# Splitting nine fp32 weight pieces of the first FFN into high and low fp32r parts, with the next layer's pieces loaded later

## The diff under test

Of the first FFN's pieces, 2 to 10 are now split like the last FFN's: ScalarE copies the raw piece to an fp32r high part, GpSimd subtracts it for the low part, and the normed stream is split once too. gate_up of these pieces is six fp32r matmuls in place of two fp32 ones. A table says at which step each split is issued. Five of the last FFN's nine splits stay in the first FFN, the other four go into steps 2 to 5 of the last FFN, and the low parts of five down pieces go behind them. Since the parts of a first-layer piece fill both places, the raw pieces 2 to 8 of the last FFN are loaded only after the matmuls that read those places.

```diff
@@ -95,7 +95,13 @@
 
 DOWN_SPLITS = [(1, j) for j in range(NP[1])]
 
-SPLIT_LAG, EARLY_DOWNS, DOWN_SLOTS = 2, 4, (7, 11, 15, 20)
+EARLY_DOWNS, DOWN_SLOTS = 4, (7, 11, 15, 20)
+
+FIRST_SPLITS = tuple(range(2, NP[0]))
+SPLIT_AT = {0: [(0, 2)], 1: [(0, 3)], 2: [(0, 4)], 3: [(0, 5)], 4: [(1, 0)], 5: [(1, 1)], 6: [(0, 6)], 8: [(0, 7)],
+            9: [(1, 2)], 11: [(1, 3)], 13: [(0, 8)], 15: [(0, 9), (0, 10)], 19: [(1, 4)]}
+LATE_SPLITS = {2: 5, 3: 6, 4: 7, 5: 8}
+LATE_DOWNS = {5: (4,), 6: (5, 6), 7: (7, 8)}
 
 SCAN_STEP = 3
 DOWN_PLACES = 6
@@ -157,8 +163,9 @@
         for h in range(NH):
             slots.setdefault(k + h, []).extend([("half_decay", (NQ + p, h)), ("half_scan", (NQ + p, h))])
         slots.setdefault(k + 2, []).append(("cmul", NQ + p))
-    for j in range(NP[1]):
-        slots.setdefault(TOKENS[0] * j + SPLIT_LAG, []).extend([("hi", (1, j)), ("lo", (1, j))])
+    for k, pieces in SPLIT_AT.items():
+        for piece in pieces:
+            slots.setdefault(k, []).extend([("hi", piece), ("lo", piece)])
     for j in range(EARLY_DOWNS):
         slots.setdefault(DOWN_SLOTS[j], []).extend([("down_hi", (1, j)), ("down_lo", (1, j))])
 
@@ -189,6 +196,8 @@
                 o.append(("x_first", 0))
             if k == 0:
                 o.append(("logits", y))
+                if y == 0:
+                    o.append(("x_split", 0))
             if k < n:
                 o.append(("tanh", i))
             turn(turned[:1])
@@ -226,8 +235,11 @@
                 o.extend(slots.get(k, []))
                 if k == n - 1:
                     o.append(("acc_sum", 1))
-            elif EARLY_DOWNS <= k + 1 < NP[1]:
-                o.extend([("down_hi", (1, k + 1)), ("down_lo", (1, k + 1))])
+            else:
+                if k in LATE_SPLITS:
+                    o.extend([("hi", (1, LATE_SPLITS[k])), ("lo", (1, LATE_SPLITS[k]))])
+                for j in LATE_DOWNS.get(k, ()):
+                    o.extend([("down_hi", (1, j)), ("down_lo", (1, j))])
 
     ffn(0)
     o.extend([("own", 1), ("z_own", 1), ("gate", 1), ("turn_y", 1), ("renorm", 1), ("turn_x", 1), ("x_parts", 1)])
@@ -303,8 +315,8 @@
 
 
         xn_next = sb("xn_next", [P, NH, L])
-        xn_hi = sb("xn_hi", [P, NH, OWN], F32R)
-        xn_lo = sb("xn_lo", [P, NH, OWN], F32R)
+        xn_hi = sb("xn_hi", [P, NH, L], F32R)
+        xn_lo = sb("xn_lo", [P, NH, L], F32R)
         cw = [sb(f"cw{y}", [P, NH, EXPERTS[y] + 1]) for y in range(2)]
         lg = sb("lg", [P, NH, 32])
         r_a = sb("r_a", [P, NH, NS])
@@ -606,7 +622,7 @@
                 raw(0, j)
             for j in range(NP[0]):
                 down(0, j)
-            for j in range(EARLY_PLACES):
+            for j in range(FIRST_SPLITS[0]):
                 raw(1, j)
 
             sp.wait_ge(u_ready, 2 * NH)
@@ -616,10 +632,11 @@
             sp.wait_ge(skip_ready, 2)
             for j in range(EARLY_PLACES, NP[0]):
                 raw(0, j)
-            for j in range(EARLY_PLACES, NP[1]):
-                raw(1, j)
             for j in range(NP[1]):
-
+                if j + FIRST_SPLITS[0] < NP[1]:
+
+                    sp.wait_ge(gu_psum, NH * (j + FIRST_SPLITS[0] + 1))
+                    raw(1, j + FIRST_SPLITS[0])
                 sp.wait_ge(down_done, NH * (j + 1))
                 down(1, j)
 
@@ -637,6 +654,12 @@
             for y in range(2):
                 ins = nc.gpsimd.memset(cw[y][:, :, EXPERTS[y]:EXPERTS[y] + 1], 0.5)
             ins.then_inc(const_set, 1)
+
+            def first_lo(j):
+
+                pool.wait_ge(first_hi_done, FIRST_SPLITS.index(j) + 1)
+                nc.gpsimd.tensor_tensor(wide_hl[:, j, 1], wide_raw[:, j, 1], wide_hl[:, j, 0].bitcast(F32),
+                                        ALU.subtract).then_inc(first_lo_done, 1)
 
             def lo(j):
 
@@ -706,8 +729,14 @@
                     softplus_rest(pool, nc.gpsimd, arg)
                 elif what == "skip":
                     weigh_u(arg)
+                elif what == "x_split":
+                    pool.wait_ge(x_hi_ready, 1)
+                    nc.gpsimd.tensor_tensor(xn_lo[:], xn_next[:], xn_hi[:].bitcast(F32), ALU.subtract).then_inc(x_lo_ready, 1)
                 elif what == "lo":
-                    lo(arg[1])
+                    if arg[0]:
+                        lo(arg[1])
+                    else:
+                        first_lo(arg[1])
                 elif what == "down_lo":
                     low_down(*arg)
                 elif what == "renorm":
@@ -721,6 +750,11 @@
         def _(act):
             def copy(to, src):
                 return nc.scalar.activation(to, src, ACT.Identity)
+
+            def first_hi(j):
+
+                act.wait_ge(raw_s[0][j], 16)
+                copy(wide_hl[:, j, 0], wide_raw[:, j, 1]).then_inc(first_hi_done, 1)
 
             def hi(j):
 
@@ -837,8 +871,14 @@
                     decays(arg)
                 elif what == "half_decay":
                     half_decays(*arg)
+                elif what == "x_split":
+                    act.wait_ge(xn_next_ready, NH)
+                    copy(xn_hi[:], xn_next[:]).then_inc(x_hi_ready, 1)
                 elif what == "hi":
-                    hi(arg[1])
+                    if arg[0]:
+                        hi(arg[1])
+                    else:
+                        first_hi(arg[1])
                 elif what == "down_hi":
                     high_down(*arg)
                 elif what == "prep":
@@ -1044,18 +1084,23 @@
                     y, j, t = FFN[arg]
                     toks = slice(t * P, (t + 1) * P)
                     wait(pe, hid_done, gu_before(arg) + 1)
-                    if y == 0:
+                    if y == 0 and j not in FIRST_SPLITS:
                         if j == 0:
                             pe.wait_ge(xn_next_ready, t + 1)
                         pe.wait_ge(raw_s[0][j], 16)
                         prods = [(xn_next[:, d, toks], wide_raw[:, j, 1, d * 2 * PIECE:(d + 1) * 2 * PIECE])
                                  for d in range(NH)]
                     else:
-                        if j == 0:
-                            pe.wait_ge(xn_hi_ready, 1)
-                        pe.wait_ge(wide_lo_done, j + 1)
-                        prods = [(xn[:, d], wide_hl[:, j, w, d * 2 * PIECE:(d + 1) * 2 * PIECE])
-                                 for xn, w in ((xn_hi, 1), (xn_hi, 0), (xn_lo, 1)) for d in range(NH)]
+                        if y == 0:
+                            pe.wait_ge(x_lo_ready, 1)
+                            pe.wait_ge(first_lo_done, FIRST_SPLITS.index(j) + 1)
+                        else:
+                            if j == 0:
+                                pe.wait_ge(xn_hi_ready, 1)
+                            pe.wait_ge(wide_lo_done, j + 1)
+
+                        prods = [(xn[:, d, toks], wide_hl[:, j, w, d * 2 * PIECE:(d + 1) * 2 * PIECE])
+                                 for xn, w in ((xn_hi, y), (xn_hi, 1 - y), (xn_lo, y)) for d in range(NH)]
                     for i, (xn, w) in enumerate(prods):
                         if y and j == 0 and i == 2 * NH:
                             pe.wait_ge(xn_lo_ready, 1)
@@ -1493,7 +1538,7 @@
                 elif what == "x_parts":
                     if arg:
                         dve.wait_ge(xn_hi_ready, 1)
-                        nc.vector.tensor_tensor(xn_lo[:], turned(0), xn_hi[:].bitcast(F32),
+                        nc.vector.tensor_tensor(xn_lo[:, :, 0:OWN], turned(0), xn_hi[:, :, 0:OWN].bitcast(F32),
                                                 ALU.subtract).then_inc(xn_lo_ready, 1)
                     else:
                         split_b(1, 2)
```

More of the change, by code:

```diff
@@ L444, in build @@
         cw_ready = sem("cw_ready")
+        x_hi_ready = sem("x_hi_ready")
+        x_lo_ready = sem("x_lo_ready")
+        first_hi_done = sem("first_hi_done")
+        first_lo_done = sem("first_lo_done")
         wide_hi_done = sem("wide_hi_done")
```

## What the kernel has to compute

```python
x = x + tanh(g_xattn[0]) * L0_xattn(ctx, layernorm(x))      # scan over 256 tokens, 16 states
x = x + tanh(g_ffn[0])   * L0_ffn(layernorm(x))             # 14 experts of 176, shared 352, top 2
x = x + tanh(g_xattn[1]) * L1_xattn(ctx, layernorm(x))      # scan again
x = x + tanh(g_ffn[1])   * L1_ffn(layernorm(x))             # 16 experts of 128, shared 256, top 2

def ffn(xf):                                # xf: [tokens, 256], dense over the experts
    g = silu(einsum('td,efd->etf', xf, wg)) # gate
    u = einsum('td,efd->etf', xf, wu)       # up
    o = einsum('etf,edf->etd', g * u, wd)   # down
    return einsum('etd,te->td', o, combine) + silu(xf @ sg.T) * (xf @ su.T) @ sd.T
```

## Baseline

| stretch, us | what runs | PE | DVE | ACT | POOL | PEclk |
|---|---|---|---|---|---|---|
| whole span | | 86% | 81% | 58% | 52% | |
| 65 to 75 | first FFN begins | 7.40 | 9.72 | 5.44 | 2.12 | 0.83 |
| 75 to 85 | first FFN and scan | 10.00 | 9.40 | 7.21 | 7.55 | 1.00 |
| 95 to 105 | the same | 10.00 | 9.74 | 7.84 | 9.02 | 1.00 |
| 105 to 115 | the same | 10.00 | 9.48 | 7.20 | 8.94 | 1.00 |
| 115 to 125 | end of the first FFN | 10.00 | 5.70 | 4.17 | 6.35 | 1.00 |
| 125 to 135 | second layer's gate and norms | 9.43 | 6.15 | 2.54 | 1.25 | 1.00 |
| 135 to 145 | last FFN | 10.00 | 8.21 | 4.63 | 3.79 | 1.00 |
| 145 to 157 | last FFN, end | 8.99 | 5.66 | 4.05 | 2.65 | 1.00 |

### One profiled run, no edit

The page is one execution under the profiler, slowest core; times in us unless marked ns, Lnnn a source line. Parts: engine busy times, 40 slices in busy tenths (PEclk is TensorE's granted clock), DMA queues, the critical chain, the costliest instruction groups (busy, mean ns, idle before and its releaser), DMA issues.

```text
span 156.9 us, 2124 instructions; the slowest of 8 cores (154.9 to 156.9 us)
## 1 busy us (share of the span) xinstructions
PE 135.6 (86%) x544; PEld 82.3 (52%) x544; DVE 127.4 (81%) x299; ACT 90.4 (58%) x205; POOL 81.0 (52%) x67
## 2 busy tenths in 40 slices
PE   6495667996698499759999999999999998999992
PEld 2263333432245254435556556556656744888892
DVE  0885999999997859999999999999973893678652
ACT  3248999889690125147668678677644431264540
POOL 3003157767684610504489989979978111036410
PEclk9958555899999999987999999999999999999999
DMA  5799999994000049972012023022022000000000
GB/s 144 167 309 335 330 282 323 325 337 182 0 0 0 0 159 299 326 257 96 2 67 71 4 67 67 0 67 67 4 67 67 2 0 0 0 4 2 0 0 33
DMA packets 7355, 17.50 MB, mean 112 GB/s; under 512 B 1072, under 2 KB 1840, under 8 KB 7344
## 3 DMA queue, kind: packets, MB, share of 16 engines
q1 hardware_dynamic: 7200, 17.24, 36.1%
q10 hardware_dynamic: 144, 0.13, 0.3%
HBM read 17.24 MB, written 0.13 MB: 111 GB/s over the span
## 4 chain that ended last, share of the span: by engine, by line
PE 66%; DVE 12%; ACT 7%; issue 5%; POOL 4%; DMA 4%; SPq 1%; DVEq 0%; POOLq 0%; ACTq 0%
PE ps_gu L1062 29%; PE ps_out L1092 16%; PE ps_out L982 4%; PE ps_t L1074 4%; DMA ctx_t<-ctx_in 4%; DVE state L1461 3%; POOL state L580 3%; PE ps_out L977 2%; ACT ps_decay L824 2%; PE ps_b L941 2%; PE ps_b L1062 2%; DVE cw L1416 1%; PE ps_b L957 1%; PE ps_out L968 1%; PE ps_x L924 1%
## 5 line engine op out<-in xcount | busy, mean ns | idle before, releaser
L1062 PE MATMUL ps_gu<-wide_raw,xn_next 128*128 128x512 f32 x88 | 43.3, 618 | 0.0
L644 POOL TENSOR_TENSOR wide_hl<-wide_raw,wide_hl 128x1024 fp32r<-128x1024 f32 x9 | 21.2, 2360 | 20.1 <-ACT wide_hl L723 20.1
L902 ACT ACTIVATE th<-ps_gu 128x256 f32<-128x256 f32 x29 | 11.1, 383 | 24.1 <-PE ps_gu L1062 24.1
L1062 PEld LDWEIGHTS ps_gu<-wide_raw,xn_next 128*128 128x128 f32 x88 | 16.3, 196 | 12.1 <-issue 11.6
L1092 PE MATMUL ps_out<-down_w,hid_t 128*128 128x256 f32 x88 | 22.5, 382 | 0.0
L580 POOL TENSOR_TENSOR state<-state,c_now 128x1024 f32<-128x1024 f32 (+1 forms) x9 | 17.9, 1995 | 7.9 <-DVE state L1461 7.9
L1473 DVE TENSOR_TENSOR_SCAN state<-ps_x,state 128x512 f32<-128x512 f32 x16 | 19.6, 1223 | 0.6
L1434 DVE SCALAR_TENSOR_TENSOR hid<-ps_gu,cw,th 128x128 f32<-128x128 f32 (+11 forms) x63 | 18.3, 335 | 0.9
L651 POOL TENSOR_TENSOR down_lo<-down_w,down_hi 128x512 fp32r<-128x512 f32 x9 | 11.5, 1282 | 13.0 <-ACT down_hi L723 13.0
L809 ACT ACTIVATE ps_x<-delta,a_neg 128x255 f32<-128x255 f32 x32 | 14.0, 473 | 5.3 <-DVE delta L1150 3.7
L1515 DVE SCALAR_TENSOR_TENSOR th<-th,ps_gu 128x256 f32<-128x256 f32 x29 | 11.9, 410 | 5.3 <-ACT th L902 5.1
(11 more groups left out here) (191 smaller groups left out, 240.7 us busy)
## 6 DMA issues: line engine op xcount, KB each, us to landing
wide_raw<-wide_in SPq DMA_DIRECT2D x20, 512.0 KB, 11.1
down_w<-down_in SPq DMA_DIRECT2D x20, 256.0 KB, 12.2
pack<-pack_in SPq DMA_DIRECT2D x2, 273.0 KB, 6.3
conv_w<-conv_in SPq DMA_DIRECT2D x2, 133.0 KB, 3.8
x<-x_in SPq DMA_DIRECT2D x1, 256.0 KB, 3.3
ctx_t<-ctx_in ACTq DMA_DIRECT2D x1, 129.5 KB, 2.8
ctx_t<-ctx_in SPq DMA_DIRECT2D x1, 129.5 KB, 5.5
out<-x_own SPq DMA_DIRECT2D x1, 128.0 KB, 1.9
```

Source lines behind the costliest of these rows:

```text
L644: nc.gpsimd.tensor_tensor(wide_hl[:, j, 0], wide_raw[:, j, 0], wide_hl[:, j, 1].bitcast(F32), ALU.subtract).then_inc(wide_lo_done, 1)
L1062: mm = pe.matmul(gu_bank(arg)[:], xn, w, start=(i == 0), stop=(i == len(prods) - 1))
```

## Expected

The prediction took TensorE and VectorE as near their limits during the scan, TensorE alone setting its end. Gain 3.1 us less helper costs of 0.8 us gave 2.3 us net, 156.6 us, range 153.8 to 159.4 us.

## Timing with the edit

Change in run time: +3.2%.

The changed kernel took 164.4 us, the median of 4 runs (163.95 to 165.25), against 158.84 us (158.63 to 159.88) for the kernel before beside it: a ratio of 1.032, with an interval of 1.027 to 1.038. It became slower by 5.6 us.

The account below looks back on a forecast made before the run.

Parts of the forecast that it names:

- GpSimd's added work: First FFN: five more splits give GpSimd 11.8 us, making it full; its queue counted within the 0.8 us cost.
- VectorE and TensorE are both close to their limits: During the scan: TensorE busy throughout 75 to 125 us, VectorE 9.4 to 9.7 of every 10 us up to 115.
- the prediction's 0.21 us: First FFN's gate_up: TensorE's saving per split step, 1.97 us in fp32 against 1.76 us split; 3.8 us over 18 steps.
- 3.1 us were forecast: Whole gain in the first FFN: 0.8 us of tanh waits beside the scan and 2.3 us at its end.
- The gain at the end of the first FFN: After the scan: TensorE gets ahead, so 2.3 of the 3.7 us of VectorE's waits for the last two tanhs go.
- ScalarE's two high parts in a row: First FFN, step 15: ScalarE makes both ahead of the next decay; counted within a 0.3 us cost.
- A queue of low parts behind the four late splits: Last FFN: four splits take 9.4 us of GpSimd, the down pieces' low parts queue behind them; cost 0.5 us.
- The other side named in the prediction: ScalarE's high parts hold decays at some six steps, last low parts end late: 159.5 to 163 us; slower by over 1%, 0.13.

## Looking back

### Why the prediction was wrong

The forecast was 156.6 us, faster by 2.3 us; the measured time is 164.4 us, slower by 5.6 us.

**The main cause: GpSimd's long subtractions held VectorE's small router operations.** The change puts three subtractions of 2.35 us each, the low parts of three pieces, into the stretch in which VectorE ranks the experts (the router: from VectorE's copy of the first FFN's logits to its silu of step 2). The low part of the normed stream, 1.27 us, ends just ahead of it. There VectorE works from SBUF to SBUF, and three operations of 0.17 to 0.19 us took 2.28, 2.15 and 1.57 us. The stretch went from 7.52 to 10.81 us. With just these four subtractions left out it took 5.47 us, and the undisturbed cores spanned 153.8 to 156.1 us where the cores of the changed kernel had spanned 160.6 to 162.2 us. In the kernel before, three such subtractions added to that stretch, and nothing else, made it 12.20 us.

The Trainium skill states under "SBUF — State Buffer", in the section on SBUF's two separate sides, that VectorE and GpSimd share a pair of ports that is locked for a whole instruction, taken by a VectorE operation in a two-port mode, or by one with two SBUF inputs if the GpSimd operation reads SBUF. For operations with two inputs and with one the runs agree: beside a subtraction, two-input operations of 0.19 us took up to 2.28 us and one-input reductions 0.17 us; beside memsets, which read nothing, two-input operations took 0.19 us. A cast with one input was held as well, by subtractions and by memsets (1.57 and 1.76 us); in which mode it ran, no run here shows.

**The step that failed first: GpSimd's added work was taken as a queue only.** The prediction counted 11.8 us of extra GpSimd work, priced GpSimd's and ScalarE's queues at 0.3 us in the first FFN and 0.5 us in the last, and put what a running subtraction does to VectorE at nothing, without a reason; the runs showed 3.29 us in the router in its place. The trace of before held the answer: the last router operation, `cw<-r_e,mask`, on 28 elements, took 2.23 us, where its neighbour took 0.19, because the one subtraction that then ran beside the router began at 62.46 us. That is 2.05 us of the 7.52, which the kernel before already paid.

**The claim that VectorE and TensorE are both close to their limits was right for the scan, and the reason why so little was gained.** A split step saves more than the prediction's 0.21 us: in the chain of work that ended last, the gate_up matmuls of a step take 1.72 to 1.77 us in fp32 and, at most steps, 1.39 to 1.46 us as six fp32r ones, so some 0.3 us less. But VectorE's work beside the scan did not change. With the four subtractions left out, and so no router operation held, steps 2 to 8 took 17.46 us in place of 18.00, steps 8 to 15 20.52 in place of 20.80, and steps 15 to 21 17.55 in place of 17.77: 1.0 us in all, where 3.1 us were forecast. Some 0.3 us even of this goes with TensorE's clock and not with its cheaper work: in the kernel before, on five cores the granted clock fell (0.83 on average from 66 to 76 us) and steps 2 to 8 took 17.99 to 18.05 us, on three it stayed at 1.00 and they took 17.66 to 17.67 us; without the subtractions it stayed at 1.00 on every undisturbed core. The gain at the end of the first FFN was mis-sized: the two waits shrank from 3.69 to 2.65 us, by 1.0 and not by 2.3 us.

**ScalarE's two high parts in a row were priced too low.** The prediction named them, at step 15, ahead of the next decay, within its 0.3 us. They delayed the tanh of step 16, and VectorE waited 1.20 us for it, about what the two later waits had shrunk by. GpSimd was not the cause: the wait is 1.20 us too with the four subtractions beside the router left out, where the low part of that piece was ready before TensorE asked for it.

**The last FFN: the mechanism was right, the size was not.** A queue of low parts behind the four late splits was forecast at 0.5 us and cost 1.46 us (22.34 to 23.80 us). GpSimd's work from 142.74 to 158.5 us without a gap ends just before the last down matmuls. With the low parts of the four late splits left out too, it took 22.32 us.

**The other side named in the prediction was, in the main, the wrong one.** It had ScalarE's high parts hold the scan's decays, for 159.5 to 163 us. ScalarE's high parts do stand ahead of a copy that TensorE waits for, and TensorE paused for 6.1 us, from 67.2 to 73.3 us; the granted clock was then 0.50 until 77 us, which is 1.2 in place of 2.4 GHz. But with the four subtractions out and the high parts in the same places the pause was 1.8 us, the clock stayed at 1.00, and steps 2 to 8 took 17.46 us, less than before. So the long pause and the low clock followed from the held router operations; they belong to steps 2 to 8 of the changed kernel, which took 0.5 us more than before and 1.0 us more than without the subtractions.

The terms on one scale, from the logits' copy on: +3.29 us in the router, +0.49 in steps 2 to 8, -0.50 in the rest of the first FFN's steps, +0.14 in the gate and norms, +1.46 in the last FFN: +4.9 us. Some 0.7 us ahead of the copy is left open. With the four subtractions beside the router and the four in the last FFN left out, and all fp32r matmuls, high parts and later loads kept, the same stretches took 96.4 us, where the kernel before took 99.4.

### What to carry to other kernels

Before work is moved to GpSimd, read what VectorE does in that stretch: here, operations with two SBUF inputs (and a cast from SBUF to SBUF) lay still until a GpSimd subtraction of 2.35 us that reads SBUF had ended, and a chain of small dependent ones paid at each meeting, 2.28, 2.15 and 1.57 us. Operations that take one input from PSUM ran unhindered: the scan's took 0.68 and 1.22 us each, all sixteen times, with GpSimd busy for 9.84 of the 10 us from 95 to 105 us beside them. An operation on 28 elements that takes 2.2 us is a wait in disguise, and the page counts it as busy. Where one engine sets the pace (VectorE beside the scan), a gate_up made cheaper by some 18% on TensorE returned 0.7 to 1.0 us over 18 steps, less than the helpers' added work cost elsewhere.

### What the runs showed that was not expected

- GpSimd's memsets did not hold operations with two SBUF inputs (0.17 and 0.19 us beside them), but they did hold a cast of 16 elements from SBUF to SBUF, for 1.6 us, until the run of memsets ended.
- A held operation shows no idle time before it; its own duration grows (0.19 to 2.28 us), so the chain of waits names VectorE.
- One and the same kernel differed in this from core to core: in the kernel before, after the held router operation, the granted clock fell on five cores and not on the other three, and steps 2 to 8 took some 0.3 us more on the five.
- Each of two subtractions back to back held a VectorE operation: in the kernel before with three subtractions added beside the router, the product that writes `r_e` was held to 64.50 us and the one that writes `r_a`, begun at 64.82 us, to 66.93 us.
- The kernel before itself loses 2.05 us to one subtraction beside its router: the stretch takes 7.52 us with it and 5.47 us where none runs.
